# Routing batch by batch, shared experts last, and the norm applied on VectorE, in a four-layer transformer kernel on one core

## The chip, the cores and the metric

The kernel runs on one core of a Trainium2 chip. The metric is the device time of one execution in microseconds (us), the median of several executions. All arithmetic is in float32.

## The reference

Eight batches of 112 tokens by 256 features go through four layers, each a cross attention and a feed-forward part. Cut to what matters here (`ln` is a layer norm; each line adds to `x`):

```python
x = x + attn0(ln(x), ctx)                    # 16 heads, context of 375 rows
x = x + ffn0(ln(x))                          # 8 dense experts, gated
x = x + block1(ln(x), ctx)                   # self attention, MLP, cross attention, MLP; own ln with gain and shift
x = x + moe1(ln(x))                          # 64 experts, top 8 of each token, capacity 128, plus one shared expert
x = x + attn2(ln(x), ctx)
x = x + u_plus_experts(ln(x))                # 16 dense experts, top 2 weights, plus shared
x = x + attn3(ln(x), ctx)
x = x + ffn3(ln(x))

def moe1(x):                                 # all 8 x 112 tokens as one list
    probs = softmax(x @ router_w.T); topk_w, ids = top_k(probs, 8)
    pos = running count of each expert's tokens, in the order of the tokens
    xb = rows of x put at expert * 128 + pos
    y = (silu(xb @ w_gate) * (xb @ w_up)) @ w_down          # per expert
    shared = silu(x @ s_gate) * (x @ s_up) @ s_down         # per token, no routing
    return sum of each token's 8 weighted rows of y + shared
```

The places in the experts' lists depend on a running count, so the eight batches' routing steps follow each other in a fixed order.

## The kernel before, in words

The program has three phases. **Phase A** covers everything up to the routing and the shared expert. **Phase B** is the loop over the 64 routed experts. **Phase C** covers the last two layers. Between them every engine arrives at a barrier, and the pool engine (GpSimd) releases all.

In phases A and C the eight batches are split over two **lanes**: lane 0 takes batches 0, 2, 4, 6, lane 1 batches 1, 3, 5, 7; `n` = 0 to 3 counts a lane's batches. Each lane has its own four PSUM banks and its own semaphores. The two lanes share the engines. Each stage (`attn0`, `ffn0`, `attn1`, `mlp1`, `attn2`, `mlp2`, `route1`, ...) has a `main` part and a `tail` part, each a list of short steps (table `STAGES`). Each lane has a stream of main steps, one of tail steps and one of steps ahead, six streams in all (digits 0 to 2 are lane 0, 3 to 5 lane 1). A long string of digits, `ORDER_A` or `ORDER_C`, says which stream goes next. Every engine's instruction queue is written in that one order, so an instruction that waits holds all that stand behind it on its engine. The rules in `may_go` and `before_both` say which orders are allowed.

`PHASE_A` goes through attn2, mlp2 and route1 in two halves (`n` = 0, 1, then `n` = 2, 3). In each half all attention comes first, then both MLPs of a lane, then both routings.

A **norm** at the end of a stage has these steps. Step `a`, `b` (VectorE, `variance` and `guess`): statistics (L1453, L1454), half of the variance (L1461) and a first guess of the inverse deviation (L1462). Step `c` (GpSimd, `normalise`): three Newton rounds of two 112x1 instructions (L620, L621). Step `d` (GpSimd, L627): mean and deviation are applied to the 112x256 rows. Then TensorE turns the rows (L780), ScalarE copies them out of PSUM (L1258, L1261 or L1272), and the next stage's matmuls read them. Two norms of the second layer, called n2, also have a gain and a shift (L644, L645), on GpSimd too.

**Routing** of one batch (`route1`): `lg` 64 logits on TensorE, row maximum on VectorE (L1667), exponential on ScalarE (L1357); `ra` to `rc` top 8 and weights (L1670 to L1684); `pos` running counts on TensorE (L775); `pa` to `pc` the places (L1687 to L1700); `given`, at which TensorE waits for the last of these; `sc0` to `sc3` eight indirect DMAs issued by GpSimd, which write token numbers to the experts' list (L704). The shared expert is route1's tail: `gu`, `glu`, `dn`, `res`. Its hidden state is 96 wide, so its matmuls are those with 96 in their shape.

At the start of phase C, GpSimd issues eight indirect DMAs for each lane's first batch (L736, function `fetch`), which bring the routed experts' rows; VectorE adds them to `x` (L1754, steps `ca` to `cd`) and takes the statistics, then GpSimd applies the norm, and `turn0` turns it.

## Time and profile before

| what | value |
|---|---|
| median of 3 runs | 1763.29 us (1749.97 to 1763.86) |
| profiled execution, its own time | 1758.19 us |
| its span, first to last instruction | 1756.2 us |
| mean granted TensorE clock | 0.932 of full |
| TensorE matmul busy | 1465.2 us (83%) |
| VectorE busy | 924.8 us (53%), in 2427 instructions |
| GpSimd busy | 675.2 us (38%) |
| ScalarE busy | 489.0 us (28%) |

The span is 2 us shorter than the execution's own time. Phase A ends at about 1007 us, phase B at about 1231 us. "Idle before, releaser" in a row of the profile says how long an engine stood still before an instruction and whose work ended that.

### The profile page before, as it was taken

Reading aid. Unit: us, or ns where it says so; the run is one execution under the profiler, and the core shown is the slowest. Engines: PE = TensorE matmul, PEld = TensorE weight load, DVE = VectorE, ACT = ScalarE, POOL = GpSimd, SP = SyncE. Lnnn points to the kernel's source line nnn. Section 1 sums busy time; section 2 is a strip of 40 time slices with the busy share of each in tenths; the row PEclk is TensorE's granted clock in tenths of the full one; section 3 lists DMA queues with packets and bytes.
Section 4 is the critical chain, followed back from the end, with each engine's and each line's share of the span. In section 5 each row is a group of like instructions: output and inputs, shape, how many; then the busy total and the mean of one; then the engine's idle time right before and its main releaser. Section 6 shows DMA issues by size and latency. Waiting matters only on the chain.

```text
span 1756.2 us, 34469 instructions
## 1 busy us (share of the span) xinstructions
PE 1465.2 (83%) x13736; PEld 1104.3 (63%) x13736; DVE 924.8 (53%) x2427; ACT 489.0 (28%) x1017; POOL 675.2 (38%) x1269
## 2 busy tenths in 40 slices
PE   5789979789987878878878449999478999977998
PEld 3568857557875655665557349988345447744457
DVE  3676654467745425455435514444254665575763
ACT  2321234332122344433434002222232102242011
POOL 2302556621554733166125624332725023521232
PEclk9999999899999999998999669999686899998999
DMA  9000000000002000000000099997201000100000
GB/s 359 11 2 1 1 1 6 5 10 2 1 12 99 1 5 6 2 9 4 3 2 9 4 350 291 286 292 243 84 24 43 0 5 16 42 11 1 1 1 12
DMA packets 44122, 99.03 MB, mean 56 GB/s; under 512 B 8312, under 2 KB 24240, under 8 KB 43088
## 3 DMA queue, kind: packets, MB, share of 16 engines
q1 hardware_dynamic: 35152, 68.01, 11.8%
q0 software_dynamic: 8256, 15.84, 3.1%
q10 hardware_dynamic: 576, 13.25, 1.8%
q8 instruction: 99, 1.62, 0.4%
q14 instruction: 39, 0.32, 0.1%
HBM read 86.78 MB, written 10.29 MB: 55 GB/s over the span
## 4 chain that ended last, share of the span: by engine, by line
PE 53%; DVE 16%; POOL 15%; issue 6%; ACT 5%; DMA 4%; SPq 0%; POOLq 0%; PEld 0%; another core or an unknown queue 0%; DVEq 0%; PEldq 0%
PE bank L775 28%; DVE nmaxw L1489 4%; PE bank L822 4%; PE bank L846 3%; POOL nt_tail L620 3%; POOL M L627 3%; ACT M L1246 3%; POOL rstd_tail L621 3%; PE bank L858 3%; PE bank L873 2%; PE bank L791 2%; DMA W<-in_ed 2%; PE bank L796 2%; DVE M L1503 2%; PE bank L854 1%
## 5 line engine op out<-in xcount | busy, mean ns | idle before, releaser
L775 PEld LDWEIGHTS bank<-xnT_all,W 128*128 128x128 f32 (+1 forms) x2624 | 327.2, 200 | 27.5 <-issue 10.9
L620 POOL TENSOR_SCALAR nt_tail<-rstd_tail,hv_tail 112x1 f32<-112x1 f32 x288 | 104.0, 361 | 618.0 <-DVE rstd_tail L1462 597.8
L775 PE MATMUL bank<-xnT_all,W 128*128 128x112 f32 (+1 forms) x2624 | 334.3, 285 | 7.6 <-DVE slot_all L1700 2.6
L1489 DVE TENSOR_REDUCE nmaxw<-bank 112x4 f32<-112x1500 f32 x96 | 165.3, 1722 | 214.9 <-PE bank L822 214.9
L1246 ACT ACTIVATE M<-bank 125x1344 f32<-125x1344 f32 x96 | 123.9, 1291 | 167.0 <-PE bank L846 167.0
L775 PE MATMUL bank<-W,M 128*112 128x256 f32 (+2 forms) x544 | 148.0, 400 | 14.3 <-DVE x_all L1588 8.4
L775 PE MATMUL bank<-W,xnT_all 128*112 128x512 f32 (+4 forms) x416 | 143.5, 487 | 1.9 <-ACT xnT_all L1258 1.6
L775 PE MATMUL bank<-M,W 128*96 128x128 f32 x1024 | 127.2, 279 | 5.2 <-DMA W<-in_ed 3.7
L775 PEld LDWEIGHTS bank<-M,W 128*96 128x96 f32 x1024 | 119.0, 166 | 17.5 <-DMA W<-in_ed 7.8
L775 PEld LDWEIGHTS bank<-W,M 128*112 128x112 f32 (+2 forms) x544 | 94.2, 192 | 32.2 <-issue 10.2
L721 POOL DMA_INDIRECT M<-xn,M x64 | 62.6, 978 | 132.8 <-PEq L1088 124.7
L775 PEld LDWEIGHTS bank<-W,xnT_all 128*112 128x112 f32 x416 | 68.0, 183 | 64.4 <-issue 54.0
L1724 DVE COPY M<-bank 128x256 f32<-128x256 f32 x64 | 27.2, 425 | 147.6 <-PE bank L1082 147.6
L780 PE MATMUL bank<-consts,M 112*128 112x112 f32 x176 | 36.4, 292 | 81.7 <-POOL M L627 80.3
L846 PEld LDWEIGHTS bank<-M 32*125 32x125 f32 x2304 | 83.4, 199 | 31.6 <-DVE M L1493 15.8
L858 PE MATMUL bank<-M 125*32 125x112 f32 x2304 | 80.4, 276 | 26.5 <-ACT M L1246 26.5
L822 PE MATMUL bank<-M 32*112 32x375 f32 x768 | 90.2, 541 | 13.0 <-ACT M L1252 4.1
L621 POOL TENSOR_SCALAR rstd_tail<-nt_tail,rstd_tail 112x1 f32<-112x1 f32 x288 | 87.8, 305 | 29.3
L1277 ACT ACTIVATE M<-bank 128x224 f32<-128x224 f32 (+1 forms) x96 | 34.3, 357 | 231.5 <-PE bank L775 231.5
L846 PE MATMUL bank<-M 32*125 32x112 f32 x2304 | 91.4, 291 | 5.0 <-DVE M L1493 4.9
L858 PEld LDWEIGHTS bank<-M 125*32 125x32 f32 x2304 | 58.8, 116 | 51.4 <-ACT M L1246 45.0
L780 PEld LDWEIGHTS bank<-consts,M 112*128 112x128 f32 x176 | 21.2, 151 | 107.6 <-POOL M L627 53.4
(226 smaller groups left out, 2445.9 us busy)
## 6 DMA issues: line engine op xcount, KB each, us to landing
W<-in_eg SPq DMA_DIRECT2D x64, 384.0 KB, 3.8
W<-in_ed SPq DMA_DIRECT2D x64, 192.0 KB, 4.7
y<-M SPq DMA_DIRECT2D x64, 128.0 KB, 4.5
W<-in_wc SPq DMA_DIRECT2D x1, 6672.0 KB, 29.8
W<-in_wa ACTq DMA_DIRECT2D x1, 6152.0 KB, 18.3
W<-in_wa ACTq DMA_DIRECT2D x1, 4096.0 KB, 29.7
W<-in_wb SPq DMA_DIRECT2D x1, 3584.0 KB, 12.3
cx<-in_ctxT SPq DMA_DIRECT2D x16, 187.5 KB
```

Of the source, the lines that this page charges most:

```text
L620: now(pool.tensor_scalar(t, y, y, hv, ALU.mult, ALU.mult))
L621: now(pool.tensor_scalar(y, t, 1.5, y, ALU.subtract, ALU.mult))
L627: return pool.tensor_scalar(dst, src, mv[0:TQ, 0, 0:1], rstd[0:TQ, 0:1], ALU.subtract, ALU.mult)
L721: pool.indirect_dma_start(xg[r], None, xn1_d, bass.IndirectOffsetOnAxis(ap=at, axis=0)).then_inc(xg_in[r], 16)
L775: last = nc.tensor.matmul(out, l, r, start=n == 0, stop=n == len(pairs) - 1)
L780: last = nc.tensor.transpose(bank[:, c * TQ:(c + 1) * TQ], rows[:, c * 128:(c + 1) * 128], ident[0:TQ, 0:TQ])
L791: L.k_sums.by(nc.tensor.matmul(bank[:, 0:TK], wk[:, m * 128:(m + 1) * 128], context, start=True, stop=True))
L822: last = nc.tensor.matmul(L.heads4[g][0:TQ, 0:TK], L.Q[quarter[g], c, :], L.K[quarter[g], c, :], start=True, stop=True)
L846: last = nc.tensor.matmul(L.heads4[g][0:KP, j * TQ:(j + 1) * TQ], L.K[quarter[g], c, j * KP:(j + 1) * KP], L.Q[quarter[g], c, :], start=D ...
L858: last = nc.tensor.matmul(L.A[quarter[g], 0:TQ], L.V[0:KP, j, h * 32:(h + 1) * 32], L.PT[0:KP, g, j, :], start=j == 0, stop=j == KJ - 1)
L1246: L.probs_ready.by(nc.scalar.activation(L.PT[0:KP].rearrange("p g j t -> p g (j t)"), L.four[0:KP, :, 0:KJ * TQ], ACT.Exp))
L1489: L.nmax_ready.by(v.tensor_reduce(L.nmaxw[:, c, 16:128:32], L.four[0:TQ, :, 0:TK], AX_X, ALU.max, negate=True))
```

## The change

Four things are changed.

1. `route1` has no tail any more. The shared expert is a stage of its own, `shared`, and stands behind everything else in phase A, for all eight batches. In each half the blocks of a lane now go mlp2 and route1 of one batch, then mlp2 and route1 of the next.
2. The step `d` of every norm moves from GpSimd to VectorE (`applied`). GpSimd keeps the Newton rounds (`inverse_std`) and signals a new semaphore, `rstd_ready`. The n2 norms with gain and shift become two VectorE instructions in place of three on GpSimd (`own_norm`).
3. In phase C, GpSimd issues lane 0's eight first fetches ahead of the order; lane 1's eight are steps `i0` to `i3`.
4. `ORDER_A` and `ORDER_C` are new strings throughout. Some semaphores are shared to make room.

```diff
-    "route1": ("lg ra rb rc pos pa pb0 pb1 pb2 pb3 pc given sc0 sc1 sc2 sc3", "gu glu dn res free"),
+    "route1": ("lg ra rb rc pos pa pb0 pb1 pb2 pb3 pc given sc0 sc1 sc2 sc3", ""),
+    "shared": ("gu glu dn", "res free"),
-    "xattn": ("ca k cb k3 cc v cd xa xb xc xd turn0 q f0 f1 f2 f3 " + GROUPS,
+    "xattn": ("i0 i1 i2 i3 ca k cb k3 cc v cd xa xb xc xd turn0 q f0 f1 f2 f3 " + GROUPS,
...
-PHASE_A = [["attn0", "ffn0", "attn1", "mlp1"], ["attn2", "mlp2", "route1"]]
+PHASE_A = [["attn0", "ffn0", "attn1", "mlp1"], ["attn2", "mlp2 route1"], ["shared"]]
...
 ORDER_A = (
-    "30303033333033000030033030303030303030303030303030333300030030033000013410400440030033313033043030130434044044"
+    "00030003030303330330300333303030303030303030303030303030303003000003033330003433313030330314033010430131030314403013"
...
-            def normalise(L, kind, name, src, dst):
+            def inverse_std(L, kind, name):
...
                 for i in range(3):
                     now(pool.tensor_scalar(t, y, y, hv, ALU.mult, ALU.mult))
-                    now(pool.tensor_scalar(y, t, 1.5, y, ALU.subtract, ALU.mult))
-                yield f"{name}d"
-                if dst is L.xn:
-                    if L.xn_used:
-                        L.xT_sums.wait(pool)
-                    L.xn_used = True
-                return pool.tensor_scalar(dst, src, mv[0:TQ, 0, 0:1], rstd[0:TQ, 0:1], ALU.subtract, ALU.mult)
+                    last = pool.tensor_scalar(y, t, 1.5, y, ALU.subtract, ALU.mult)
+                    if i < 2:
+                        now(last)
+                L.rstd_ready[kind].by(last)
...
-                now((yield from normalise(L, "tail", "n2", xo[b], x1[b])))
+                yield from inverse_std(L, "tail", "n2")
                 yield "n2e"
-                now(pool.tensor_tensor(x1[b], x1[b], row(g), ALU.mult))
-                L.xn_ready.by(pool.tensor_tensor(x1[b], x1[b], row(beta), ALU.add))
...
             def xattn(L, b, n):
-                L.xi_ready.by((yield from normalise(L, "main", "x", x[b], L.xi)))
+                for k in range(0, TOP1, 2):
+                    yield f"i{k // 2}"
+                    if n == 0 and L.s == 1:
+                        fetch(L, b, (k, k + 1))
+                yield from inverse_std(L, "main", "x")
...
-            for L in lanes:
-                fetch(L, L.s, range(TOP1))
-                L.xn_used = False
+            fetch(lanes[0], 0, range(TOP1))
...
+            def applied(L, kind, src, dst, name):
+
+                st, mv, hv, rstd, nt = L.norm[kind]
+                yield f"{name}d"
+                L.rstd_ready[kind].wait(v)
+                if dst is L.xn:
+                    if L.xn_used:
+                        L.xT_sums.wait(v)
+                    L.xn_used = True
+                return v.tensor_scalar(dst, src, mv[0:TQ, 0, 0:1], rstd[0:TQ, 0:1], ALU.subtract, ALU.mult)
+
+            def own_norm(L, src, dst, g, beta):
+
+                st, mv, hv, rstd, nt = L.norm["tail"]
+                yield "n2d"
+                L.rstd_ready["tail"].wait(v)
+                now(v.scalar_tensor_tensor(dst, src, mv[0:TQ, 0, 0:1], row(g), ALU.subtract, ALU.mult))
+                yield "n2e"
+                L.xn_ready.by(v.scalar_tensor_tensor(dst, dst, rstd[0:TQ, 0:1], row(beta), ALU.mult, ALU.add))
```

**What moves on TensorE at the end of phase A.** Before, the last stretch of the queue holds the logits (112x64, from `xnT_all`), the running counts (from `r1` and `r3`, whose last digit is the lane), the turns of the last norms (L780) and the shared experts (96 in the shape) mixed together:

```order
L1008 MATMUL bank<-W,M 112x256 x8
L780 MATMUL bank<-consts,M 128x112 x2
L775 MATMUL bank<-W,xnT_all 112x64 x2
L780 MATMUL bank<-consts,M 128x112 x2
L775 MATMUL bank<-r1_1,consts 112x64
L775 MATMUL bank<-r3_1,ones 112x64
L775 MATMUL bank<-W,xnT_all 112x64 x2
L775 MATMUL bank<-xnT_all,W 96x112 x8
L780 MATMUL bank<-consts,M 128x112 x2
L775 MATMUL bank<-r1_0,consts 112x64
L775 MATMUL bank<-r3_0,ones 112x64
L775 MATMUL bank<-W,M 112x256 x2
```

In the changed kernel (L764 is the old L775, L769 the old L780, L997 the old L1008, the second half of an MLP) the same engine has at this place whole MLPs between the routing steps, and no shared expert:

```order
L764 MATMUL bank<-W,xnT_all 112x64 x2
L764 MATMUL bank<-xnT_all,W 128x112 x16
L764 MATMUL bank<-r1_1,consts 112x64
L764 MATMUL bank<-r3_1,ones 112x64
L997 MATMUL bank<-W,M 112x256 x8
L769 MATMUL bank<-consts,M 128x112 x2
L764 MATMUL bank<-W,xnT_all 112x64 x2
L764 MATMUL bank<-xnT_all,W 128x112 x16
L764 MATMUL bank<-r1_0,consts 112x64
L764 MATMUL bank<-r3_0,ones 112x64
L997 MATMUL bank<-W,M 112x256 x8
L769 MATMUL bank<-consts,M 128x112 x2
```

The MLP of a lane's last batch now stands behind the routing of its batch before. The counts of lane 1 stand between the two halves of lane 0's MLP, and those of lane 0 between the halves of lane 1's. All matmuls of the shared experts stand behind these.

**What moves on GpSimd at the start of phase C.** Before, `x1_all` (lane 0's eight fetches) and `xo_all` (lane 1's) come first, then lane 0's Newton rounds and the norm applied:

```order
L736 DMA x1_all<-y,slot_all 112x256 x8
L736 DMA xo_all<-y,slot_all 112x256 x8
L620 TENSOR_SCALAR nt_main_0<-rstd_main_0,hv_main_0 112x1
L621 TENSOR_SCALAR rstd_main_0<-nt_main_0,rstd_main_0 112x1
L620 TENSOR_SCALAR nt_main_0<-rstd_main_0,hv_main_0 112x1
L621 TENSOR_SCALAR rstd_main_0<-nt_main_0,rstd_main_0 112x1
L620 TENSOR_SCALAR nt_main_0<-rstd_main_0,hv_main_0 112x1
L621 TENSOR_SCALAR rstd_main_0<-nt_main_0,rstd_main_0 112x1
L627 TENSOR_SCALAR M<-x_all,mv_main_0,rstd_main_0 112x256
L736 DMA x1_all<-y,slot_all 112x256 x2
L620 TENSOR_SCALAR nt_main_1<-rstd_main_1,hv_main_1 112x1
L621 TENSOR_SCALAR rstd_main_1<-nt_main_1,rstd_main_1 112x1
```

In the changed kernel (L724 is the old L736, L625 and L626 the old L620 and L621):

```order
L724 DMA x1_all<-y,slot_all 112x256 x8
L724 DMA xo_all<-y,slot_all 112x256 x6
L625 TENSOR_SCALAR nt_main_0<-rstd_main_0,hv_main_0 112x1
L626 TENSOR_SCALAR rstd_main_0<-nt_main_0,rstd_main_0 112x1
L625 TENSOR_SCALAR nt_main_0<-rstd_main_0,hv_main_0 112x1
L626 TENSOR_SCALAR rstd_main_0<-nt_main_0,rstd_main_0 112x1
L625 TENSOR_SCALAR nt_main_0<-rstd_main_0,hv_main_0 112x1
L626 TENSOR_SCALAR rstd_main_0<-nt_main_0,rstd_main_0 112x1
L724 DMA xo_all<-y,slot_all 112x256 x2
L724 DMA x1_all<-y,slot_all 112x256 x8
L625 TENSOR_SCALAR nt_main_1<-rstd_main_1,hv_main_1 112x1
```

Lane 0's rounds moved ahead of two of lane 1's eight fetches, the applied norm is gone from this queue, and all eight fetches for lane 0's next batch now stand ahead of lane 1's rounds.

**What moves on VectorE in a norm with gain and shift.** In the changed kernel the queue of VectorE in ffn0 has the two new instructions (L1480, L1482) of lane 0 behind expert work of the other lane (L1524, L1525 and L1599, the old L1513, L1514 and L1588):

```order
L1524 SCALAR_TENSOR_TENSOR M<-M,bank 128x224
L1525 SCALAR_TENSOR_TENSOR M<-M,bank 128x224
L1599 SCALAR_TENSOR_TENSOR x_all<-bank,gate0_all,x_all 112x256
L1480 SCALAR_TENSOR_TENSOR x1_all<-xo_all,mv_tail_0,W 112x256
L1482 SCALAR_TENSOR_TENSOR x1_all<-x1_all,rstd_tail_0,W 112x256
L1444 BN_STATS st_tail_0<-x1_all 112x6
L1445 BN_AGGR mv_tail_0<-st_tail_0 112x2
L1524 SCALAR_TENSOR_TENSOR M<-M,bank 128x224
L1525 SCALAR_TENSOR_TENSOR M<-M,bank 128x224
L1599 SCALAR_TENSOR_TENSOR x_all<-bank,gate0_all,x_all 112x256
L1452 TENSOR_SCALAR hv_tail_0<-mv_tail_0 112x1
L1453 TENSOR_SCALAR rstd_tail_0<-hv_tail_0 112x1
```

Before, L1480 and L1482 had no counterpart here; the queue went from the expert work straight to the statistics of `x1_all`, which waited for GpSimd's L645.

## Rows read from the trace of the kernel before

**Rows 1.** Page part 4, the chain that ended last: shares by engine, by line.

```profile
PE 53%; DVE 16%; POOL 15%; issue 6%; ACT 5%; DMA 4%; SPq 0%; POOLq 0%; PEld 0%; another core or an unknown queue 0%; DVEq 0%; PEldq 0%
PE bank L775 28%; DVE nmaxw L1489 4%; PE bank L822 4%; PE bank L846 3%; POOL nt_tail L620 3%; POOL M L627 3%; ACT M L1246 3%; POOL rstd_tail L621 3%; PE bank L858 3%; PE bank L873 2%; PE bank L791 2%; DMA W<-in_ed 2%; PE bank L796 2%; DVE M L1503 2%; PE bank L854 1%
```

**Rows 2.** Waits of TensorE on the applied norm: us in total, times, longest.

```profile
PE bank L780 <- POOL M L627: 80.3, 39, 16.4
```

**Rows 3.** Waits of VectorE on the norm's shift, the same columns.

```profile
DVE st_tail L1453 <- POOL x_all L645: 24.6, 7, 5.5
```

**Rows 4.** Groups on GpSimd by line and form: busy us, mean ns, idle before.

```profile
L620 POOL TENSOR_SCALAR nt_tail<-rstd_tail,hv_tail 112x1 f32<-112x1 f32 x288 | 104.0, 361 | 618.0 <-DVE rstd_tail L1462 597.8 <-POOL rstd_tail L621 0.2
...
L627 POOL TENSOR_SCALAR M<-x_all,mv_tail,rstd_tail 112x256 f32<-112x256 f32 x56 | 70.2, 1254 | 5.1
...
L704 POOL DMA_INDIRECT token<-tok_all,scat_all x64 | 60.7, 949 | 27.6 <-issue 20.1 <-DVE slot_all L1700 7.5
```

**Rows 5.** Groups on VectorE by line and form, the same columns.

```profile
L1588 DVE SCALAR_TENSOR_TENSOR x_all<-bank,gate_all,x_all 112x256 f32<-112x256 f32 x64 | 30.7, 480 | 14.4 <-PE bank L775 13.9
...
L1475 DVE TENSOR_TENSOR xo_all<-xo_all,bank 112x256 f32<-112x256 f32 x32 | 13.4, 419 | 44.8 <-PE bank L1008 30.3 <-PE bank L873 14.5
```

**Rows 6.** VectorE and GpSimd in order of time, 946 to 950 us: start, us.

```profile
946.28 1.50 POOL L627 TENSOR_SCALAR M<-xo_all,mv_tail,rstd_tail 112x256 f32<-112x256 f32 x1
...
946.97 0.25 DVE L1671 TENSOR_SCALAR r<-r,sc 112x64 f32<-112x64 f32 x1
...
947.74 0.72 POOL L656 TENSOR_TENSOR xo_all<-xo_all,x_all 112x256 f32<-112x256 f32 x1
947.84 0.68 DVE L1674 TENSOR_SCALAR r<-r 112x64 f32<-112x64 f32 x1
```

**Rows 7.** VectorE in order of time: statistics, then one batch's routing.

```profile
963.01 0.42 DVE L1453 BATCH_NORM_STATS2 st_tail<-x_all 112x6 f32<-112x256 f32 x1
...
963.94 0.15 DVE L1670 RECIPROCAL sc<-sc 112x1 f32<-112x1 f32 x1
...
965.00 0.20 DVE L1674 TENSOR_SCALAR r<-r 112x64 f32<-112x64 f32 x1
...
971.56 0.17 DVE L1700 CAST slot_all<-slotf 112x8 uint32<-112x8 f32 x1
```

**Rows 8.** TensorE in order of time, first half's MLPs and routing.

```profile
744.05 3.62 PE L1008 MATMUL bank<-W,M 128*112 128x256 f32 x16
...
797.28 3.27 PE L775 MATMUL bank<-xnT_all,W 128*96 128x112 f32 x16 [2.62 <-DVE slot_all L1700]
```

**Rows 9.** TensorE, next attention: lane 0, a shared expert, lane 1.

```profile
808.36 2.79 PE L791 MATMUL bank<-M,W 128*128 128x375 f32 x8 [0.58 <-DVE x_all L1475]
...
817.34 1.77 PE L775 MATMUL bank<-xnT_all,W 128*96 128x112 f32 x16
...
824.12 2.16 PE L791 MATMUL bank<-M,W 128*128 128x375 f32 x6
```

**Rows 10.** TensorE, second half's MLPs and routing.

```profile
931.20 3.80 PE L1008 MATMUL bank<-W,M 128*112 128x256 f32 x16
...
998.33 1.12 PE L775 MATMUL bank<-W,M 96*112 96x256 f32 x4 [0.51 <-DVE x_all L1475]
```

**Rows 11.** GpSimd, end of phase A.

```profile
1005.98 0.94 POOL L704 DMA_INDIRECT token<-tok_all,scat_all  x1 [2.40 <-issue]
1009.63 0.61 POOL L717 DMA_DIRECT2D M<-token  x1 [2.71 <-remote]
```

**Rows 12.** Busy time in the first half's window: PE, PEld, DVE, ACT, POOL, granted clock, DMA share, GB/s.

```profile
747.60:808.30 60.70, 44.26 (x261) 38.14 (x259) 35.05 (x169) 16.36 (x46) 40.89 (x72) 0.80 0.04 9
```

**Rows 13.** Start of phase C, GpSimd and TensorE in order of time.

```profile
1234.23 0.95 POOL L736 DMA_INDIRECT x_all<-y,slot_all  x1
...
1258.57 0.61 PE L780 MATMUL bank<-consts,M 112*128 112x112 f32 x2 [16.36 <-POOL M L627]
...
1265.14 0.39 PE L780 MATMUL bank<-consts,M 112*128 112x112 f32 x2 [0.21 <-POOL M L627]
```

More of the change, by code:

```diff
@@ L1539, in attn0 @@
                 values(L, (2,), L.O, row("bv0", KP))
+                L.xi_ready.by((yield from applied(L, "main", x[b], L.xi, "x")))
                 yield "q"
@@ L1629, in attn1_tail @@
                 yield from tail_variance(L, xo[b], PHASE_A, "attn1", n, "na")
+                L.xn_ready.by((yield from applied(L, "tail", xo[b], L.xn, "n")))
             def mlp1_tail(L, b, n):
@@ L1655, in attn2_tail @@
                 yield from tail_variance(L, xo[b], PHASE_A, "attn2", n, "na")
+                norm = applied(L, "tail", xo[b], L.xn, "n")
+                yield next(norm)
+                if n == 2:
+                    v.wait_ge(xn1_stored[L.s], 16 * n)
+                L.xn_ready.by((yield from norm))
             def mlp2_tail(L, b, n):
@@ L1660, in mlp2_tail @@
                 yield from tail_variance(L, x[b], PHASE_A, "mlp2", n, "na")
+                norm = applied(L, "tail", x[b], L.xn, "n")
+                yield next(norm)
+                if n:
+                    v.wait_ge(xn1_stored[L.s], 16 * n)
+                L.xn_ready.by((yield from norm))
             def route1(L, b, n):
@@ L1713, in _ @@
             v.wait_ge(first_done, 2)
+            for L in lanes:
+                L.xn_used = False
             run(PHASE_A, ORDER_A, {
@@ L1761, in xattn @@
                 norm = variance(L, "main", x[b], "x")
-                yield next(norm)
-                if n:
-                    L.xi_ready.wait(v)
                 yield from norm
+                L.xi_ready.by((yield from applied(L, "main", x[b], L.xi, "x")))
                 yield from groups(L, 16)
@@ L1773, in xattn_tail @@
                 yield from tail_variance(L, x[b], PHASE_C, "xattn", n, "na")
+                L.xn_ready.by((yield from applied(L, "tail", x[b], L.xn, "n")))
                 yield "logits"
@@ L1812, in ffn2_tail @@
                 yield from tail_variance(L, x[b], PHASE_C, "ffn2", n, "na")
+                L.xn_ready.by((yield from applied(L, "tail", x[b], L.xn, "n")))
             def attn3(L, b, n):
@@ L1839, in attn3_tail @@
                 yield from tail_variance(L, x[b], PHASE_C, "attn3", n, "na")
+                L.xn_ready.by((yield from applied(L, "tail", x[b], L.xn, "n")))
             def ffn3(L, b, n):
@@ L1853, in _ @@
             v.wait_ge(wc_in, 32)
+            for L in lanes:
+                L.xn_used = False
             run(PHASE_C, ORDER_C, {
```

151 lines of the change are left out of this document (74 added, 77 removed).

## The prediction

> **What bounds the kernel now.** I read the chain of waits first, then who waited for whom, then the two stretches that the change rebuilds, in order of time. The chain [rows 1] lies on TensorE for 53%, on VectorE for 16% and on GpSimd for 15%. TensorE is busy for 1465 us of 1756, so 291 us of its idle time are what an order can win. The applied norm alone (L627) holds 3% of the chain, 53 us, or 42 pieces of 1.25 us [rows 4]. TensorE stood still for 80.3 us, 39 times, until an L627 ended [rows 2]. Two of these waits, 16.4 and 0.2 us, belong to the start of phase C [rows 13]; the other 37 sum to 63.7 us, 1.7 us each. The reader is to see that the norm is a relay: VectorE, GpSimd, TensorE, and that its middle runner is slow.
>
> **Term 1, the norm applied on VectorE.** GpSimd loses 112 instructions of 1.25 us (one of the five forms is in [rows 4]) and 32 for gain and shift. VectorE gains 96 of the one kind and 32 of the other. No row shows this form on VectorE. The nearest one has 112x256 elements and takes 0.42 us (L1475 [rows 5]); the bounds are 0.25 us, a form with the same kind of scalar from memory but 64 columns (L1671 [rows 6]), and 0.48 us, three operands (L1588 [rows 5]). I take 0.43. The added hop from GpSimd to VectorE costs what the one to TensorE did: at the start of phase C L627 ends some 0.15 us before the turn begins [rows 13]. A norm on the path gets shorter by 1.25 - 0.43 - 0.15 = 0.67 us, by 0.62 to 0.85 at the bounds.
>
> VectorE's queue is in order, and it is busy for 53% with instructions of 924.8 / 2427 = 0.38 us, so a norm meets other work there: 0.53 x 0.38 = 0.2 us on average. That leaves 0.47 us for each of the 37 waits: -17. The n2 norms lose two GpSimd instructions (1.45 us) for one on VectorE (0.45): 1.0 us each. VectorE waited for that shift 7 times [rows 3]: -7. Against it stand 128 new instructions x 0.43 = 55 us of VectorE work. VectorE is on the chain for 16% of the time, so 9 us of these reach it: +9. Sum -15. If all 42 pieces gave 0.67 and the seven n2 norms 1.0 it would be -35; if the queue ate everything, the 9 us would remain: +9. The cover of the added work is TensorE's; in the long ffn0 and ffn2 stretches it has slack, in attention VectorE's maximum over scores is already late [rows 1].
>
> L627 takes 1250 / 256 = 4.9 ns per column [rows 4], the neighbour L1475 420 / 256 = 1.6 ns [rows 5]. The Trainium skill, page VectorE: DVE Perf Modes, section "Mode 2×_2P — use both read ports for one tensor", says that an instruction with one tensor operand, in SBUF on both sides, may handle two elements in a cycle. By this the estimate for the applied norm is nearer to the lower bound, some 0.28 us, and term 1 would be -24 by the same sum. No row here shows such an instruction in this form.
>
> **Term 2, routing batch by batch.** First half. Lane 0's first mlp2 ends at 744.05 + 3.62 = 747.7 us [rows 8]; lane 0's next attention starts at 808.4 and lane 1's at 824.1 [rows 9]: 60.7 and 76.4 us. In the new order a lane's main stream runs mlp2, tail, routing, mlp2, tail, routing, and each step waits for the one before. One such round is: MLP 7.4 us (twice the 3.7 of one half [rows 10]); two additions of 0.42 us [rows 5] and the statistics, 963.01 to 963.94 [rows 7], 1.8 us; Newton rounds 2.5 us (three times the 0.36 and 0.3 of L620 and L621 with their gaps [rows 4]); norm and hop 0.6; turn, copy, logits, maximum and exponential some 2, five short instructions; top 8 and places 7.8 us (963.94 to 971.73 [rows 7]). That is 22.1 us. Two rounds are 44, and in the second half the same. Stepping both lanes through the new order with these durations (VectorE serves both, TensorE stops at each `given`), lane 0's next attention starts 49 us after the mark and lane 1's 60. That is 12 and 16 us earlier than before. Missed hops and VectorE's clashes will take some 3 us of it; I take -10.
>
> Second half. The mark is at 935.0 us, the last scatter is issued at 1006.9 [rows 10, 11]: 72 us. Here the same stepping gives lane 1's last place at +59 and its eight scatters, 8 x (0.95 + 0.43) = 11 us [rows 4], end at +70. But the shared experts of all eight batches now stand behind. One costs 1.77 us for gate and up at full clock [rows 9] and 1.1 for down [rows 10]: 2.9 us at most, 8 x 2.8 = 22 us. About 4.5 us of it fits under lane 1's last routing, 18 us stays: +77, and +79 if the first third still runs at the lower clock. So the half is 7 us longer, having taken over four shared experts that the first half held. Since the scatters end first, the 2.7 us between the last of them and the list's load [rows 11] shrink by 1.5. ScalarE's table loads are 15 in the new program and 17 in the old, which I price at nothing. Term 2: -10 + 7 - 1.5 = -4.5, with ends of -12 (nothing missed) and +26 (the clock, below).
>
> **Term 3, start of phase C.** Eight of lane 1's fetches stood between lane 0's rows and its norm; now six do, and its norm is applied in 0.43 us. Fetches go at 1.24 us, 1234.2 to 1254.0 for 16 [rows 13]. Lane 0's turn moves from 1258.6 by -2.5 - 0.9 = -3.4 us. Lane 1's moves the other way: its last rows come 2.8 us later, and GpSimd now issues eight fetches for lane 0's next batch (10 us) ahead of lane 1's rounds, so its turn goes from 1265.1 to about 1270. TensorE works on lane 0 meanwhile. Term 3: -1, between -3.4 and +4.
>
> **Elsewhere** both strings are new, and steps only trade places; I price that at 0, within 10 us either way, since nothing in the trace says which way a swap falls. The moved wait of VectorE on the stored rows (`xn1_stored`) ends long before it is reached: the store is issued a whole round earlier.
>
> **Sum** against the profiled execution's own time: 1758.2 - 15 - 4.5 - 1 = 1738 us. The median shown is 5 us above that execution, and its three runs lie 14 us apart, so I leave the sum as it is.
>
> **The rivals.**
>
> (a) The order finds most of the gain. For it: 37 waits of 1.7 us, each longer than what is saved, so nothing caps them. 1758 - 35 - 8 - 3 = 1712. Chance 0.20.
>
> (b) VectorE's queue takes the place of GpSimd's. Each applied norm stands behind whatever the order put there, often a 1.7 us maximum that itself waits for TensorE. Then term 1 is 0: 1754. Against it: the order drawn in the section on the change puts six expert instructions between the statistics and L1480, which is just what covers the Newton rounds. Chance 0.17.
>
> (c) VectorE and GpSimd hold each other up. An instruction of VectorE on SBUF took 0.68 us instead of 0.20 and ended with GpSimd's L656 [rows 6, 7]. If each of the 42 norms on the chain paid such 0.48 us, that is +20 on the sum, 1758. Against it: L1671, which like the new form takes its scalars from memory, kept its 0.25 us in the midst of an L627 [rows 6]. Chance 0.04. The Trainium skill, page GPSIMD Engine Reference, section "1. Specifications", says that the two engines share their SBUF interfaces and contend when VectorE uses two ports or two SBUF inputs; by that rule the new instructions would be exposed if they run in the two-port form.
>
> (d) Slower: the clock. In the first half's window the granted clock was 0.80 [rows 12], but its low stretch fell on the shared experts, whose 16 matmuls took 3.27 us there [rows 8] and 1.77 at full clock [rows 9]. The new order puts the second batch's MLP of each lane between routing steps at which TensorE idles. If those four MLPs ran at the lower level, 4 x 7.4 x (3.27 / 1.77 - 1) = +25, and each slowed MLP delays the routing behind it, with four more waits at `given` of some 2 us: +8. 1738 + 33 = 1771. It decides against the change once more than half of the two stretches runs at the low level. Chance 0.15.
>
> (e) The forecast, 1738, own range 1726 to 1748. Chance 0.44.
>
> That the change does not do what it says can be excluded but for one part: "lane 1's first fetches as steps" moves only two of eight behind lane 0's norm, and is priced so.
>
> **How the numbers follow.** A measurement of this kernel can tell about 1% from no change, here 17.6 us, a time below 1740.6. Faster by more: (a) and most of (e), 0.20 + 0.30 = 0.50. Within 1%: the rest of (e), (b), (c), less 0.02 of (b) for a bad order: 0.33. Slower: (d) and that 0.02: 0.17. The range leaves out half of (a) and half of (d): 1710 to 1768.
>
> **What would show it.** Right: a VectorE group of 96 applied norms near 0.43 us; TensorE's waits for the norm under 45 us outside phase C's start; the scatters (L694) spread over each half, ended before the last shared expert; both stretches with the lengths named in term 2; the granted clock at or above 0.93. Wrong: low clock in MLPs, VectorE's instructions before L780 stretched beside GpSimd's, or waits that moved from L780 to the attention's L837 and L858.

## The result and the profile after

The changed kernel took 1694.19 us (median of six runs, 1692.89 to 1701.63). The kernel before took 1758.85 us in six runs (1749.97 to 1763.86). The ratio is 0.9644, 95% interval 0.9618 to 0.9670: 65 us less, where I had forecast 20 less and a range that ended at 1710. The direction was right and the size was wrong by a factor of three. The first two experiments below show why: the norm's move and the rest of the change give nothing when each is done alone.

First the page of the profiled execution (own time 1694.71 us): span, busy times, chain by engine and by line. They answer to [rows 1].

```profile
span 1692.9 us, 34425 instructions
PE 1440.2 (85%) x13736; PEld 1093.9 (65%) x13736; DVE 966.7 (57%) x2555; ACT 484.0 (29%) x1015; POOL 511.5 (30%) x1125
...
PE 65%; DVE 15%; DMA 6%; ACT 5%; POOL 4%; issue 4%; SPq 1%; PEld 0%; DVEq 0%; POOLq 0%; PEldq 0%
PE bank L764 34%; DVE nmaxw L1500 5%; PE bank L780 4%; PE bank L811 4%; PE bank L835 4%; DMA W<-in_ed 4%; ACT M L1237 3%; PE bank L862 3%; PE bank L847 3%; PE bank L785 2%; PE bank L997 2%; PE bank L831 1%; DMA M<-xn,M 1%; PE bank L843 1%; PE bank L1188 1%
```

GpSimd's part of the chain fell from 15% to 4%, TensorE's rose from 53% to 65%, and no line of the norm is left among the fifteen. TensorE idles for 252.7 us (1692.9 - 1440.2) where it idled for 291. That is 38 us of the 63 by which the span is shorter. The other 25 us are TensorE's own: the same 13736 matmuls took 1440 us in place of 1465, at a granted clock of 0.945 in place of 0.932 (1 is the level of 2.4 GHz, 0.5 that of 1.2 GHz; these are means over the span).

Next, who waited for whom (us in total, times, longest). The second line answers to [rows 2]. Nothing answers to [rows 3], because that wait is gone.

```profile
PE bank L826 <- DVE nmaxw L1500: 38.8, 53, 1.6
PE bank L769 <- DVE M L1473: 35.9, 13, 14.9
PE bank L769 <- DVE slot_all L1727: 11.6, 2, 6.3
DVE M L1473 <- POOL rstd_tail L626: 46.5, 29, 4.3
DVE M L1473 <- POOL rstd_main L626: 15.2, 9, 3.1
DVE x_all L1480 <- POOL rstd_tail L626: 11.1, 7, 2.2
DVE xo_all L1473 <- POOL rstd_tail L626: 9.0, 5, 2.9
```

The turn (L769, formerly L780) waited 13 times for the norm, and 14.9 and 2.5 us of that belong to the start of phase C. Elsewhere it is 18.5 us in 11 waits, where it was 63.7 us in 37. So most waits did not get shorter, as my sum had it: they disappeared, and those that are left are as long as before (1.7 us each). The last four lines are the new wait. VectorE stands for 81.8 us, 50 times, until GpSimd's Newton rounds have ended.

Two other waits of TensorE, in attention, grew a little: that for the scores' maximum from 34.0 us (43 times, then L837) to 38.8 (L826, the first line above), and that for the exponentials from 26.5 us (33 times, then L858) to 29.7 (37 times, now L847).

The new VectorE instructions by form (ns min/median/max), and the two that carry gain and shift (busy us, mean ns | idle before):

```profile
L1473 DVE TENSOR_SCALAR M<-x_all,mv_tail,rstd_tail x56: 402/413/534, 84.8 to 1670.9; 112x256 f32<-112x256 f32 x56
L1473 DVE TENSOR_SCALAR M<-xo_all,mv_tail,rstd_tail x16: 404/412/799, 246.4 to 891.7; 112x256 f32<-112x256 f32 x16
```

```profile
L1480 DVE SCALAR_TENSOR_TENSOR x_all<-xo_all,mv_tail,W 112x256 f32<-112x256 f32 x16 | 7.7, 481 | 11.2 <-POOL rstd_tail L626 11.1
L1482 DVE SCALAR_TENSOR_TENSOR x_all<-x_all,rstd_tail,W 112x256 f32<-112x256 f32 x16 | 7.7, 482 | 0.4
```

The median is 0.41 us, against the 0.43 that I took from the neighbour in [rows 5].

The first half's routing, on TensorE in order of time; it answers to [rows 8] and [rows 9]:

```profile
705.51 1.98 PE L997 MATMUL bank<-W,M 128*112 128x256 f32 x8
707.53 1.89 PE L997 MATMUL bank<-W,M 128*112 128x256 f32 x8
...
759.64 0.64 PE L769 MATMUL bank<-consts,M 112*128 112x112 f32 x2 [5.35 <-DVE slot_all L1727]
761.52 4.36 PE L780 MATMUL bank<-M,W 128*128 128x375 f32 x8
770.86 2.79 PE L780 MATMUL bank<-M,W 128*128 128x375 f32 x8 [0.22 <-DVE slot_all L1727]
```

Lane 0's first mlp2 ends at 709.4. Its next attention starts 52.1 us later (60.7 before), and lane 1's 61.4 us later (76.4 before). Now the same window as in [rows 12], with the same columns:

```profile
709.42:761.52 52.10, 32.91 (x198) 27.69 (x198) 33.69 (x162) 15.79 (x43) 32.78 (x69) 0.83 0.04 10
```

The granted clock there is 0.83, and was 0.80. The second half on TensorE, up to the first expert, answers to [rows 10]:

```profile
880.74 1.89 PE L997 MATMUL bank<-W,M 128*112 128x256 f32 x8
882.66 1.89 PE L997 MATMUL bank<-W,M 128*112 128x256 f32 x8
...
919.51 0.61 PE L769 MATMUL bank<-consts,M 112*128 112x112 f32 x2 [5.27 <-DVE M L1473]
927.21 3.66 PE L997 MATMUL bank<-W,M 128*112 128x256 f32 x16
936.16 0.60 PE L769 MATMUL bank<-consts,M 112*128 112x112 f32 x2 [5.29 <-DVE M L1473]
938.08 3.25 PE L764 MATMUL bank<-xnT_all,W 128*96 128x112 f32 x16
944.12 1.70 PE L764 MATMUL bank<-xnT_all,W 128*96 128x112 f32 x16
...
965.25 1.12 PE L764 MATMUL bank<-W,M 96*112 96x256 f32 x4 [0.56 <-issue]
982.27 0.69 PE L1073 MATMUL bank<-consts,M 128*128 128x128 f32 x2 [15.89 <-DMA M<-xn,M]
```

From lane 0's first mlp2 of this half (884.6) to the last shared expert (966.4) it is 81.8 us; this half took 72 before, without four of the eight. Of the shared experts, only the first one's gate and up runs at the low level (3.25 us for what takes 1.70). The low level also fell into the MLPs that stand between routing steps. These are the gate and up matmuls of an MLP where they ran slower; elsewhere the same 32 take 3.72 us:

```profile
731.52 4.94 PE L764 MATMUL bank<-xnT_all,W 128*128 128x112 f32 x32
905.21 5.18 PE L764 MATMUL bank<-xnT_all,W 128*128 128x112 f32 x32
921.43 5.58 PE L764 MATMUL bank<-xnT_all,W 128*128 128x112 f32 x32
```

The granted clock in these three was 0.73, 0.71 and 0.65, and TensorE had stood still for up to 2.0, for 6.3 and for 5.3 us at a time shortly ahead of them. Together with the shared expert they cost 6 us. GpSimd there, for [rows 11]:

```profile
904.13 1.02 POOL L694 DMA_INDIRECT token<-tok_all,scat_all  x1 [4.11 <-DVE slot_all L1727]
...
959.66 0.94 POOL L694 DMA_INDIRECT token<-tok_all,scat_all  x1 [2.92 <-issue]
968.45 0.62 POOL L705 DMA_DIRECT2D M<-token  x1 [7.84 <-DVEq L476]
```

The last scatter ends 5.8 us ahead of the last shared matmul (966.4), and TensorE does not wait for it. Last, the start of phase C on GpSimd and TensorE, for [rows 13]:

```profile
1193.85 0.96 POOL L724 DMA_INDIRECT x_all<-y,slot_all  x1
...
1214.20 0.61 PE L769 MATMUL bank<-consts,M 112*128 112x112 f32 x2 [14.92 <-DVE M L1473]
...
1230.22 0.61 PE L769 MATMUL bank<-consts,M 112*128 112x112 f32 x2 [2.51 <-DVE M L1473]
```

From the first fetch, lane 0's turn comes after 20.4 us (24.3 before) and lane 1's after 36.4 (30.9).

To see where the time left, I cut each span at the same four events: the first keys of attn2, the first and the last turn of an expert's rows, and the end.

| kernel | to attn2 | to experts (routing lies here) | experts | phase C | span |
|---|---|---|---|---|---|
| before | 617.6 | 405.4 | 199.7 | 533.5 | 1756.2 |
| changed | 581.0 | 401.3 | 200.0 | 510.6 | 1692.9 |
| difference | -36.6 | -4.1 | +0.3 | -22.9 | -63.3 |

The stretch that the change rebuilds gave 4 us, and 60 came from the first and the last stretch, in which nothing was changed but the norm's engine and the strings (and, in phase C, the place of eight fetches). The experts' stretch has the same instructions in every kernel of this document, and took between 199.7 and 207.6 us in the thirteen profiled executions. By so much a stretch can differ without a change in its instructions.

### The profile page after: what moved, and what is told of

The parts are those of the page before. It is cut to its first block, busy times and chain, and to the rows that moved or that the text cites. A ratio compares the mean times of both kernels' runs of the same rounds, so it can differ in the third digit from the quotient of the medians.

```text
span 1692.9 us, 34425 instructions
## 1 busy us (share of the span) xinstructions
PE 1440.2 (85%) x13736; PEld 1093.9 (65%) x13736; DVE 966.7 (57%) x2555; ACT 484.0 (29%) x1015; POOL 511.5 (30%) x1125
## 4 chain that ended last, share of the span: by engine, by line
PE 65%; DVE 15%; DMA 6%; ACT 5%; POOL 4%; issue 4%; SPq 1%; PEld 0%; DVEq 0%; POOLq 0%; PEldq 0%
PE bank L764 34%; DVE nmaxw L1500 5%; PE bank L780 4%; PE bank L811 4%; PE bank L835 4%; DMA W<-in_ed 4%; ACT M L1237 3%; PE bank L862 3%; PE bank L847 3%; PE bank L785 2%; PE bank L997 2%; PE bank L831 1%; DMA M<-xn,M 1%; PE bank L843 1%; PE bank L1188 1%
## 5 line engine op out<-in xcount | busy, mean ns | idle before, releaser
L764 PEld LDWEIGHTS bank<-xnT_all,W 128*128 128x128 f32 (+1 forms) x2624 | 325.4, 199 | 27.6 <-issue 11.0
L764 PE MATMUL bank<-xnT_all,W 128*128 128x112 f32 (+1 forms) x2624 | 330.2, 283 | 8.1 <-DVE slot_all L1727 3.2
L625 POOL TENSOR_SCALAR nt_tail<-rstd_tail,hv_tail 112x1 f32<-112x1 f32 x288 | 105.4, 366 | 593.3 <-DVE rstd_tail L1453 573.8
L764 PE MATMUL bank<-W,xnT_all 128*112 128x512 f32 (+4 forms) x416 | 145.2, 491 | 4.9 <-ACT xnT_all L1249 4.8
L764 PE MATMUL bank<-W,M 128*112 128x256 f32 (+2 forms) x544 | 141.0, 385 | 7.4 <-DVE M L1525 3.7
L764 PE MATMUL bank<-M,W 128*96 128x128 f32 x1024 | 126.9, 278 | 6.1 <-DMA W<-in_ed 4.5
L764 PEld LDWEIGHTS bank<-M,W 128*96 128x96 f32 x1024 | 119.4, 167 | 18.1 <-DVE M L1755 7.1
L764 PEld LDWEIGHTS bank<-W,xnT_all 128*112 128x112 f32 x416 | 68.5, 186 | 67.7 <-issue 54.0
L847 PE MATMUL bank<-M 125*32 125x112 f32 x2304 | 80.0, 275 | 29.7 <-ACT M L1237 29.7
L764 PEld LDWEIGHTS bank<-W,M 128*112 128x112 f32 (+2 forms) x544 | 90.5, 185 | 21.3 <-issue 5.0
L626 POOL TENSOR_SCALAR rstd_tail<-nt_tail,rstd_tail 112x1 f32<-112x1 f32 x288 | 87.7, 305 | 29.3
L847 PEld LDWEIGHTS bank<-M 125*32 125x32 f32 x2304 | 58.5, 115 | 57.8 <-ACT M L1237 51.2
L769 PE MATMUL bank<-consts,M 112*128 112x112 f32 x176 | 35.7, 288 | 48.9 <-DVE M L1473 35.9
L780 PE MATMUL bank<-cx,W 128*128 128x375 f32 x160 | 61.1, 518 | 16.6 <-DMA cols<-in_cols 12.7
## 6 DMA issues: line engine op xcount, KB each, us to landing
W<-in_wa ACTq DMA_DIRECT2D x1, 4096.0 KB, 29.7
```

What stands on the lines that cost most here:

```text
L625: now(pool.tensor_scalar(t, y, y, hv, ALU.mult, ALU.mult))
L626: last = pool.tensor_scalar(y, t, 1.5, y, ALU.subtract, ALU.mult)
L764: last = nc.tensor.matmul(out, l, r, start=n == 0, stop=n == len(pairs) - 1)
L769: last = nc.tensor.transpose(bank[:, c * TQ:(c + 1) * TQ], rows[:, c * 128:(c + 1) * 128], ident[0:TQ, 0:TQ])
L780: L.k_sums.by(nc.tensor.matmul(bank[:, 0:TK], wk[:, m * 128:(m + 1) * 128], context, start=True, stop=True))
L847: last = nc.tensor.matmul(L.A[quarter[g], 0:TQ], L.V[0:KP, j, h * 32:(h + 1) * 32], L.PT[0:KP, g, j, :], start=j == 0, stop=j == KJ - 1)
```

## The experiments

Eleven kernels were run. Each expectation stands as it was recorded. The new `ORDER_A` begins as in the first diff here, not as in the diff ahead of the prediction. The kernel before was run again beside each group of experiments, and the ratios are to these runs: 1757.6 us for the first four, 1758.8 for the next four, 1763.3 for the last three.

**The norm alone.** The routing, the fetches and both strings are those of the kernel before; `applied` and the two instructions of `own_norm` run on VectorE.

```diff
 (changed kernel)
-PHASE_A = [["attn0", "ffn0", "attn1", "mlp1"], ["attn2", "mlp2 route1"], ["shared"]]
+PHASE_A = [["attn0", "ffn0", "attn1", "mlp1"], ["attn2", "mlp2", "route1"]]
 ORDER_A = (
-    "000300030303033303303003030303...
+    "303030333330330000300330303030...
```

> The kernel before with one part of the change: mean and deviation are applied on VectorE, gain and shift too; routing, both order strings and the fetches stay as before. The changed kernel came out 64 us faster, 37 of them before the first attn2 and 23 in phase C, where I had given the norm 15 in all. Theory N, the norm's move itself: each norm in a lane's chain saves 0.7 us and I counted too few of them; then this kernel takes back at least 45 of the 64 us, about 1710 us. Theory O, the new order strings find the gain, whatever engine applies the norm: then this kernel gains 10 to 20 us, about 1742. Theory I, both are needed together (the old order has no place for the new VectorE work): gain of 0 to 10, about 1754.

Measured: 1792.51 us (ratio 1.0193, 1.0146 to 1.0239), 34 us slower than before. None of the three theories had a loss. To attn2 it was 631.8 us, +14.2, and phase C 547.5 us, +14.0. Its waits:

```profile
PE bank L771 <- DVE M L1475: 76.7, 41, 19.2
PEld bank L771 <- DVE M L1475: 50.0, 28, 5.4
DVE M L1475 <- POOL rstd_tail L631: 57.7, 29, 4.1
DVE x_all L1482 <- POOL rstd_tail L631: 27.1, 11, 3.8
```

TensorE's matmuls wait for the norm about as often and as long as in [rows 2], its weight loads too (28 times and 53.4 us before), and VectorE has a new wait for the rounds of 106 us in all (57.7, 27.1, 12.7 and 8.8). In the old string the step `d` of GpSimd cost nobody else anything while it waited, since the rounds were its own. On VectorE everything queued behind `d` waits too.

**The strings, with the routing and the fetches that belong to them, without the norm's move.** The changed kernel, with `normalise` and the gain and shift back on GpSimd.

```diff
 (changed kernel)
-                L.rstd_ready[kind].by(last)
+                yield f"{name}d"
+                return pool.tensor_scalar(dst, src, mv[0:TQ, 0, 0:1], rstd[0:TQ, 0:1], ALU.subtract, ALU.mult)
```

> The changed kernel but for one part: GpSimd applies mean, deviation, gain and shift as before. Routing batch by batch, shared experts last, both new strings and the fetch steps stay. Theory N: most of the gain is gone, about 1745 us or more. Theory O: it is kept, about 1710 us. Theory I: the new strings were laid out for the short norm, so the long one is late at every step, and the kernel comes out at 1740 to 1760. The window up to the first attn2, where the structure is the same in all kernels, tells it without the routing: 617.6 us before, 581.0 in the changed kernel.

Measured: 1754.60 us (0.9993, 0.9966 to 1.0019): no change from before, as theory I had it. The turn's wait is nearly the old one (77.9 us for 80.3):

```profile
PE bank L786 <- POOL M L629: 77.9, 30, 17.0
```

The window that the expectation names, up to the first attn2, was 608.6 us, so 9 of the 37 us are there without the norm's move. The profiled execution was the fastest of the ten (1742.72), which may be part of it; in its routing stretch it took 411.8 us, 6 more than before.

The two runs make a square: old strings 1758 with the norm on GpSimd and 1792 with it on VectorE; new strings 1755 and 1694. The move costs 34 us in one order and brings 60 in the other. Neither part has a price of its own. The new strings stand here together with the routing and the fetches that belong to them; the last experiment tells them apart by stretches.

**Norm and routing with a string that was not laid for them.** The old string of phase A was carried into the new structure step by step, each step as early as its rules allow; phase C is as before.

```diff
 (norm alone)
-PHASE_A = [["attn0", "ffn0", "attn1", "mlp1"], ["attn2", "mlp2", "route1"]]
+PHASE_A = [["attn0", "ffn0", "attn1", "mlp1"], ["attn2", "mlp2 route1"], ["shared"]]
```

> The norm on VectorE and the new structure of routing and shared experts, with an order string that keeps the old one step by step up to the first half's MLPs and from there lets each step go at its old place or as soon as the new rules allow. Phase C has the old string. Against the kernel with the norm alone it prices the routing's structure: by my prediction 4 to 5 us less from the first MLP to the first expert. A rival: with TensorE idle at each of the eight waits for the places, and slower while it is, this stretch gets longer by 10 to 30 us unless the string is laid out anew.

Measured: 1857.83 us (1.0566, 1.0508 to 1.0625). The stretch from attn2 to the experts is 478.2 us where the norm alone had 406.9: +71, where the forecasts were 4 to 5 us less and 10 to 30 us more. This is a price for the structure with a bad string, not for the structure: with its own string the same stretch is 4 us shorter than before.

**Lane 1's first fetches ahead of the order.**

```diff
 (changed kernel)
-                    if n == 0 and L.s == 1:
-                        fetch(L, b, (k, k + 1))
...
-            fetch(lanes[0], 0, range(TOP1))
+            for L in lanes:
+                fetch(L, L.s, range(TOP1))
```

> The changed kernel with lane 1's eight first fetches put back ahead of the order of phase C; the string is the new one, and its steps i0 to i3 do nothing. By my prediction this part is worth 1 us, at most 3.4: the kernel then takes 1695 to 1698 us. A rival, that the earlier turn of lane 0 starts the whole phase C earlier and gives a good part of the 23 us gained there: 1702 us or more.

Measured: 1701.19 us (0.9669, 0.9619 to 0.9720), between the two forecasts, with an interval that overlaps the changed kernel's. Phase C, where the edit is, took 511.0 us against 510.6; of the other 7 us of the span, 3.7 lie in the experts' stretch. Lane 0's turn came 22.8 us after the first fetch, against 20.4: the two fetches cost lane 0 the 2.5 us that I had worked out, and the end did not feel it within what two executions differ.

**The applied norm later in the old strings.** If the wait in line is what made the norm alone slow, then a later `d` should mend it. Every `d` was moved later by some two places, and in a second kernel by some four, as far as the rules allow: the mean distance behind the rounds in phase A goes from 2.55 to 4.06 and 5.51.

```diff
 (norm alone; the steps xd, nd, n1d, n2d, n3d two places later, in both strings)
-    "303030333330330000300330303030...
+    "303030333033330030000330303030...
```

> The kernel with the norm on VectorE and the old structure (34 us slower than before), with one thing moved in both old strings: each step that applies a norm stands two places and a half later than it did, and the steps behind it follow as soon as they may. The mean number of steps between Newton rounds and applied norm goes from 2.5 to 4.1 (the changed kernel has 3.9 and 3.2). Theory P, the place of the applied norm decides: VectorE waited in line for GpSimd's Newton rounds, and this gives back most of the 34 us and more, 1735 to 1760 us. Theory W, the whole string decides (where the other lane's work, turns and matmuls stand): this changes less than 10 us, or makes it slower, since the turns come later too: 1785 us or more.

> The same with four places and a half in place of two and a half, mean distance 5.5. Theory P: a further gain or none, under 1760 us. Theory W: slower again, as every turn, and the next stage behind it, is later: 1800 us or more.

Measured: 1793.95 us (1.0188) with two and 1862.71 us (1.0586) with four. Both are what theory W had. VectorE's wait for the rounds fell from 106 us to 64 and 43, but the time did not fall. With four, TensorE's own wait grew:

```profile
PE bank L771 <- DVE M L1475: 100.0, 48, 19.4
```

So the theory that VectorE's wait alone explains the loss falls. In the old strings there is little room for `d`: between the rounds and the turn lie 2.55 places ahead of `d` and 4.2 behind it in phase A, 2.4 and 2.8 in phase C, and behind it only 2.5 and 0.5 are left after the second shift. What one side gets is taken from the other. The new strings have more on the two sides together: 3.9 and 3.9 in phase A, 3.2 and 3.4 in phase C.

**The applied norm close behind its rounds in the new strings.** Every `d` was put right behind the Newton rounds of the same norm; all else keeps its place.

```diff
 (changed kernel; 3.91 places from rounds to d in phase A, now 0.21; 3.22 in phase C, now 0)
-    "000300030303033303303003030303...
+    "000300003303033303303003030303...
```

> The changed kernel with each applied norm pulled right behind its Newton rounds in both new strings, all else in its place as far as the rules allow (72 of 80 and 32 of 32 norms have no step between). Theory P: VectorE now waits out the 2 to 3 us of the Newton rounds at 112 norms; a third to a half of these waits reach TensorE: most of the 64 us is lost, 1740 us or more, and VectorE's waits on the rounds double from the 73 us that they are in the changed kernel. Theory W: 1695 to 1710 us.

Measured: 1756.36 us (0.9998, 0.9968 to 1.0028), as theory P had it: the whole gain is gone with this alone. VectorE's waits:

```profile
DVE M L1473 <- POOL rstd_tail L626: 105.5, 49, 4.4
DVE x_all L1480 <- POOL rstd_tail L626: 24.0, 11, 3.6
DVE M L1473 <- POOL rstd_main L626: 22.2, 10, 3.2
DVE xo_all L1473 <- POOL rstd_tail L626: 18.9, 8, 2.9
```

That is 171 us where the changed kernel has 82, and TensorE's wait for the norm hardly moved (36.7 us, 14 times). What got late is everything else that VectorE does: the waits of TensorE's matmuls for other work of VectorE sum to 121.4 us, where they were 86.8 in the changed kernel. That is 34.6 of the 36.5 us by which TensorE idles longer (1754.8 - 1465.6 = 289.2 for 252.7). Its matmuls took the other 25 us (1465.6 for 1440.2, at a granted clock of 0.932).

**Gain and shift of the n2 norms back on GpSimd.**

```diff
 (changed kernel)
-                now(v.scalar_tensor_tensor(dst, src, mv[0:TQ, 0, 0:1], row(g), ALU.subtract, ALU.mult))
...
+                now(pool.tensor_tensor(x1[b], x1[b], row(g), ALU.mult))
```

> The changed kernel, but the 16 norms with gain and shift are applied on GpSimd with three instructions as before; the 96 plain ones stay on VectorE, the strings are the new ones. They all lie ahead of the first attn2, where 37 of the 64 us were won. If their chain (2.9 us on GpSimd for 1.0 on VectorE) is what the first stretch gains, it loses 16 x 1.9 x the share on the path, 12 to 25 us: 1706 to 1720 us. If the plain norms and the strings carry it: 1695 to 1702 us.

Measured: 1702.69 us (0.9686, 0.9647 to 0.9724), 8.5 us more than the changed kernel, between the two forecasts; the two intervals just overlap. The stretch to attn2, which holds most of these norms, took 11.1 us more; phase C, which holds none, took 4.5 us less. The wait of [rows 3] is back:

```profile
DVE st_tail L1451 <- POOL x_all L653: 30.9, 10, 5.1
```

**One and two places earlier, two places later, in the new strings.** The middle of the scale between the changed kernel and the close one, and its other side.

```diff
 (changed kernel; the steps xd, nd, n1d, n2d, n3d shifted in both strings; here two later)
-    "000300030303033303303003030303...
+    "000300033003033033303003030303...
```

> The changed kernel with the step of every applied norm one place earlier in both strings: 3.12 and 2.41 places behind its Newton rounds (changed kernel 3.91 and 3.22, kernel before 2.55 and 2.41), 25 and 9 of them with none between. If the gain hung on the distance as a sum over the norms, with the full distance 1694 us and with none of it 1756 us, a step less (a fifth of the way in the first string, a quarter in the second) would cost about 62 x 0.22 = 14 us: near 1708 us. If the rest of the string carries the gain and the distance only has to be above nothing, 1694 to 1700 us.

> The same with two places earlier: 2.50 and 1.69 places behind the Newton rounds, so as near as in the kernel before, 33 and 19 of them with none between. By the distance as a sum 1694 + 62 x 0.41 = 1720 us, and VectorE's waits for the Newton rounds between 82 us (changed kernel) and 171 us (none between), near 120 us. If the rest of the string carries the gain, below 1705 us.

> The same with two places later: 5.47 and 4.91 places behind the Newton rounds, only 2.5 and 2.3 ahead of the step on TensorE that takes the result. Theory: VectorE's waits for the Newton rounds fall below 82 us, but TensorE now waits for the applied norm, so the time rises: between 1700 and 1740 us. The rival, that more distance is always better while VectorE waits at all: at or below 1694 us.

| `d` in the new strings | places behind its rounds (A, C) | VectorE waits for rounds | turn waits for norm (matmul, weight load) | median us | ratio, 95% |
|---|---|---|---|---|---|
| close | 0.2, 0 | 171 | 36.7, 7.6 | 1756.4 | 0.9998 [0.9968, 1.0028] |
| 2 earlier | 2.5, 1.7 | 124 | 39.7, 7.3 | 1717.5 | 0.9750 [0.9684, 0.9816] |
| 1 earlier | 3.1, 2.4 | 102 | 38.6, 7.2 | 1708.5 | 0.9717 [0.9652, 0.9782] |
| as changed | 3.9, 3.2 | 82 | 35.9, 5.1 | 1694.2 | 0.9644 [0.9618, 0.9670] |
| 2 later | 5.5, 4.9 | 44 | 69.0, 21.6 | 1728.7 | 0.9828 [0.9763, 0.9893] |

Two rows of the last kernel show the other side:

```profile
PE bank L769 <- DVE M L1473: 69.0, 31, 16.2
DVE M L1473 <- POOL rstd_tail L626: 28.9, 18, 4.3
```

The three came near what was expected from the distance: 1708, 1720, and between 1700 and 1740. Between close and as changed the time falls by 62 us while VectorE's wait falls by 89 and TensorE's wait for the norm does not change: each microsecond of VectorE standing in line cost 0.7. Two places further the wait passes to TensorE and the time rises. And with `d` as near to its rounds as in the kernel before (2.5 and 1.7 places, before 2.55 and 2.41), the new strings still give 1717.5 us where the old ones with the same norm give 1792.5. So of the 98 us between the strings the distance explains about 23 (18 if the ratios are compared, since the kernel before ran slower beside these three), and some 75 lie elsewhere. By stretches:

| kernel | to attn2 | to experts | experts | phase C | span |
|---|---|---|---|---|---|
| old strings, norm on VectorE | 631.8 | 406.9 | 204.6 | 547.5 | 1790.8 |
| new strings, `d` 2 earlier | 590.0 | 408.2 | 207.6 | 512.8 | 1718.6 |
| new strings, as changed | 581.0 | 401.3 | 200.0 | 510.6 | 1692.9 |

The 75 us lie in the first stretch (42) and in phase C (35), where the structure is the same but for eight fetches that gave 0.4 us. So they belong to the order, and not to the new routing.

What stays open is which of the other moves in the strings carry them. A shift of single stages would tell it; I have not tried that.

## Why the prediction was wrong

**What bounds the kernel: right, with one part left out.** The norm was a relay of VectorE, GpSimd and TensorE, and TensorE's idle time was what an order could win. What I left out is that TensorE's busy time can fall with it: 25 of the 63 us, at a granted clock of 0.945 for 0.932. The sum had no term for this on the good side, only rival (d) on the bad one. The two do not go together strictly: the kernel with the new strings and the norm on GpSimd idled for 296 us, as long as the kernel before, and its matmuls took 1445 us at 0.941.

**Term 1, the failed step: the price of a wait.** The durations were right (0.41 for 0.43 us, 0.48 for 0.45, and the hop). The step "that leaves 0.47 us for each of the 37 waits: -17" took the number of waits as fixed and the queue as an average of 0.2 us. Both failed. With the old string, VectorE's queue ate more than everything: +34, beyond even the end "+9", with 106 us in which `d` held the whole in-order queue while the rounds ran. I had priced what an arriving norm meets, and not what stands behind a waiting norm; the close kernel shows that this alone can cost 62 us. With the new string 26 of the 37 waits vanished. Outside the routing stretch and the start of phase C the kernel won some 56 us (36.6 + 22.9 - 4.0), where term 1 had -15. Of its parts, "the n2 norms -7" measured 8.5, with mean and deviation moved back as well.

**"Elsewhere both strings are new ... I price that at 0, within 10": failed.** Without the norm's move the strings, routing and fetches together are worth 4 us, within the bounds of this term and within the measurement. With the norm on VectorE they are worth 98 (1792.5 to 1694.2). I added up two things that only exist together. The page of the profile could not give the number, but the two strings gave the sign of one part of it: the steps between `c` and `d` rose from 2.55 to 3.91 in phase A and from 2.41 to 3.22 in phase C. I looked at one such place and used it only against rival (b).

**Term 2: the working was near, the agreement of its sum is in part luck.** -4.5 against -4.1 for the whole stretch. First half 49 and 60 us forecast for the two lanes, plus some 3 for misses, against 52.1 and 61.4: -8.6 and -15.0 for -10. Second half +77 to the last shared expert against 81.8, so +9.8 for +7, and the scatters end first, as forecast. The list is loaded 2.1 us after the last shared matmul, where 2.7 were to shrink by 1.5. Followed along lane 0, the parts that the term prices come to -8.6 + 9.8 - 0.6 = +0.6. The stretch is 4.1 us shorter nevertheless, since 1.7 us were won between the first keys of attn2 and the first mark (130.1 us before, 128.4 now) and 3.6 between lane 0's next attention and the second mark (126.6, 123.0), which the term does not price.

**Term 3: right.** Lane 0's turn came 4.0 us sooner for 3.4, lane 1's 5.5 later for 5, and the end felt 0.4 of the fetches.

**The rivals.** (a), the full gain at 1712, was the nearest, and the time went 18 us past it. Its reason, that each wait is longer than what is saved, was wrong in kind, since most waits went altogether. (b) is what the norm alone shows, and worse than priced; the new strings prevent it. The argument against it there was the right one and I gave it no size. (c): the applied norm's median of 0.41 us excludes it as a rule; two of the 96 took 0.80. (d) came in part: the granted clock rose from 0.80 to 0.83 in the window of [rows 12], but three of the MLPs between routing steps and one of eight shared experts ran partly or wholly at the low level, which cost 6 us where the rival had 25 and 8. In the second half it is 4.9 us, as much as this half came out longer than the 77 forecast.

By the Trainium skill, page VectorE: DVE Perf Modes, section "Mode 2×_2P — use both read ports for one tensor", an instruction with one tensor operand, in SBUF on both sides, may handle two elements in a cycle, and my estimate from this was some 0.28 us. The trace does not agree for this form: 0.412 us for 256 columns, as long as the neighbour with two tensors of [rows 5] (0.419).

The signs named ahead: VectorE's group near 0.43 (yes), TensorE's waits for the norm under 45 us outside phase C's start (18.5, far under), the scatters ended first (yes), the stretches as long as named (the first half yes, the second 5 us longer), the clock above 0.93 (0.945). Of the signs of being wrong, low clock in MLPs came for three of them, and the two waits in attention grew by 8 us together, where the norm's fell by 44.

## What to carry to other kernels

A step that is moved to another in-order engine brings its wait with it, and that engine's other customers pay for it: here 0.7 us of time for each microsecond that VectorE stood in line, between two kernels that differ in the place of this step alone. So such a move and the order around it are priced together, by how many steps lie between the producer and the moved step and between that and its consumer, before and after; an "order alone" and a "move alone" that are both worth nothing say nothing about the pair. And where TensorE's idle time falls, its busy time can fall as well, which a sum of waits leaves out.

## What the runs showed of the hardware

The norm applied over 112x256 took 0.41 us on VectorE and 1.25 us on GpSimd [rows 4]. The same 13736 matmuls were busy for 1440 us at a granted clock of 0.945, 1465 at 0.932 and 1527 at 0.893 (`d` four places later in the old strings). One of the two slow applied norms, in the changed kernel, VectorE and GpSimd in order of time:

```profile
265.56 0.73 POOL L659 TENSOR_TENSOR xo_all<-xo_all,x_all 112x256 f32<-112x256 f32 x1
265.64 0.80 DVE L1473 TENSOR_SCALAR M<-xo_all,mv_tail,rstd_tail 112x256 f32<-112x256 f32 x1 [0.94 <-POOL rstd_tail L626]
266.36 0.84 DVE L1514 RECIPROCAL M<-M 128x112 f32<-128x112 f32 x1
266.37 0.73 POOL L660 TENSOR_TENSOR xo_all<-xo_all,W 112x256 f32<-112x256 f32 x1
```

It lies beside an addition on GpSimd and ends 0.15 us after it; the instruction of [rows 6] ended 0.06 us after its neighbour. It happened twice in 96, so it is no cost here. The Trainium skill, page GPSIMD Engine Reference, section "1. Specifications", says that the two engines share their SBUF interfaces and contend when VectorE uses two ports or has two SBUF inputs. The overlap in these rows would fit that; whether this form, with one tensor and two scalars from memory, is such a case, no run here isolated.
